# A four-stage transformer on eight cores: rotary weights prepared by GpSimd, a split weight fold and a moved copy in the first attention

## The chip, the cores and the metric

The kernel is one program on all 8 cores of one Trainium2 chip. Each core has five engines that run their own instruction queues in order: TensorE (PE, matrix products), VectorE (DVE), ScalarE (ACT), GpSimd (POOL) and SyncE (SP, which issues transfers). They wait for each other by semaphores that the kernel sets by hand. The metric is the device time in microseconds of the slowest core.

## The reference

Two transformer blocks on `x` of 4 x 512 x 256, each of the four stages followed by a residual sum and a layer norm. The change is in the first stage only, a latent attention with 16 heads:

```python
q = _rms_norm(x @ q_a_w, q_a_ln_w) @ q_b_w           # 256 -> 192 latents -> 16 heads x (128 + 64)
q_nope, q_rope = (q[..., :QK_NOPE], q[..., QK_NOPE:])
ckv = x @ kv_a_w
kv_c, k_rope = (ckv[..., :KV_LORA], ckv[..., KV_LORA:])
kv = _rms_norm(kv_c, kv_a_ln_w) @ kv_b_w             # 64 latents -> 16 heads x (128 keys + 128 values)
...
q_rope, k_rope = _apply_rope_interleave(q_rope, k_rope, cos, sin)
scores = jnp.einsum('bhqd,bhkd->bhqk', qf, kf) * scale   # qf, kf: nope and rope parts joined
scores = jnp.where(causal[None, None], scores, jnp.finfo(scores.dtype).min)
out = jnp.einsum('bhqk,bhkd->bhqd', jax.nn.softmax(scores, axis=-1), v)
return out.transpose(0, 2, 1, 3).reshape(B, T, H * V_HEAD) @ o_w
```

After it come a gated feed-forward with 8-bit weights, a plain attention with 16 heads of 16, and a feed-forward whose weights are first rounded to 4-bit floats.

## The kernel before, in words

Two cores share one batch row of 512 tokens (`TT` = 4 tiles of 128) and both compute its whole first stage. Keys are kept as their 64 latents, so the key weights are multiplied into the query weights once ("fold", `fold_weights(i)`, i = 0 to 3, four heads each: 12 small TensorE products). The products of TensorE round their inputs, so each weight is held as a high part (`w_hi`, rounded) and a low part (`w_lo`, what the rounding left). There are two kinds: the folded ones (index 0 of `w_hi`'s fourth dimension, `cut_fold` on ScalarE and `fold_low` on VectorE) and the rotary ones (index 1, from the loaded `wr`, `cut_rope` on ScalarE, `cut_rope_first` and `cut_rope_second` on VectorE). All are scaled by a norm weight per row, `lnq_s`. The latents of the queries likewise have `qn_hi` and `qn_lo`.

The heads are done in pairs, n = 0 to 7. For a pair TensorE makes the rotary queries (`fold_rope`, five products of 128x512) and the others (`fold_nope`, five more); VectorE rotates the first (`rope_start`, `rope_swapped`, `rope_sum`), ScalarE copies the second (`nope`). Then come the heads (n, 0) and (n, 1), each in three steps i of the causal rows: i = 0 the first two tiles of 128 queries (128 and 256 keys), i = 1 the third (384 keys), i = 2 the fourth (512 keys). One step runs through four engines: TensorE `scores`, VectorE `maxima` (mask and row maximum), ScalarE `exps` (exponential and row sum), VectorE `inverses`, GpSimd the product of the probabilities with the inverse (L523); one head later TensorE transposes them (`transpose_probs`), and a copy takes the result out of its bank to `pT`: ScalarE for i = 0, VectorE for i = 1 and 2 (L1410, `copy_probs`). With two such banks, a transposition waits for the copy two before it. `contexts` multiplies by the values when both heads of a pair are there.

The order on each engine is written out by hand; nothing is planned at build time. Around the change it is: in the start, SyncE issues all loads at once in the order of their use, the rotary weights of pairs 0 and 1 first (L457), those of pairs 2 to 7 later (L463). TensorE runs warming products (`keep_warm`, `WARM` at the start, `GAPS` between steps) whose results nobody reads. GpSimd also issues the loads of the 8-bit codes after the first head (L528) and casts those codes in 24 pieces between heads (L515). In the last kernel stage `keep_busy` multiplies a bf16 copy of a constant, which GpSimd makes in two casts (L508, L531).

## Time and profile before

| | |
|---|---|
| median of 2 runs | 240.4 us (239.22 and 241.59) |
| the profiled execution, slowest core | 240.61 us |
| span of its slowest core (core 6), first to last instruction | 238.8 us |
| spans of the eight cores | 235.8 to 238.8 us |
| busy, TensorE / VectorE / ScalarE / GpSimd | 224.4 / 179.2 / 131.7 / 122.4 us |
| chain that ended last, TensorE / VectorE / ScalarE / GpSimd | 67% / 12% / 9% / 1% |

The page is one execution of the slowest core. Times count from the start of its span. A timeline merges neighbours of one line: start, duration, engine, line, operation, what it writes and reads, form, count, and in brackets how long the engine stood idle before and who released it. The clock figure is the granted clock of TensorE as a share of 2.4 GHz; its lower level is 1.2 GHz, 0.5. A busy TensorE at the lower clock does half the work. The first attention runs from the start of the span to about 145 us.

### The profile page before, as it was taken

The page shows a single profiled execution, that of the slowest core. Times are in us where ns is not written, and L with a number is a line of the kernel's source. Part 1 is how long each engine was busy: PE and PEld are TensorE (multiplying, and loading weights), DVE is VectorE, ACT ScalarE, POOL GpSimd, SP SyncE. Part 2 cuts the span into 40 slices and gives each one's busy share as a digit, 9 for nine tenths or more (in the row PEclk, how much of TensorE's full clock was granted, in tenths as well). Part 3 has the DMA queues.
Part 4 walks back from the last instruction along what each step waited for, and adds up shares of the span by engine and source line. Part 5 has one row for each costly group of instructions (what it writes and reads, how often), then busy time and mean ns, then how long its engine had stood idle before and what let it go on. Part 6 is the DMA issues. An engine that isn't in the chain of part 4 may idle for free.

```text
span 238.8 us, 4325 instructions; the slowest of 8 cores (235.8 to 238.8 us)
## 1 busy us (share of the span) xinstructions
PE 224.4 (94%) x1436; PEld 160.1 (67%) x1436; DVE 179.2 (75%) x505; ACT 131.7 (55%) x367; POOL 122.4 (51%) x126
## 2 busy tenths in 40 slices
PE   7999987999999999999999999999898998899992
PEld 2667754667666665666566689999775675667592
DVE  1278799675986999999985968769768677976544
ACT  2274646265382919283836134555776678780594
POOL 1020146456696887868695001401189999962400
PEclk9999996799999999999999999999999999999999
DMA  6989999704041000004540000000000000000001
GB/s 169 176 252 289 219 330 358 211 0 155 21 110 70 1 0 4 0 3 42 49 130 3 0 0 0 3 1 4 0 0 0 3 0 0 3 1 4 0 3 44
DMA packets 13766, 15.86 MB, mean 66 GB/s; under 512 B 9520, under 2 KB 10416, under 8 KB 13104
## 3 DMA queue, kind: packets, MB, share of 16 engines
q1 hardware_dynamic: 13168, 12.42, 20.3%
q0 software_dynamic: 432, 3.15, 4.1%
q8 instruction: 12, 0.20, 0.3%
q14 instruction: 10, 0.08, 0.1%
q10 hardware_dynamic: 144, 0.01, 0.1%
HBM read 15.32 MB, written 0.26 MB: 65 GB/s over the span
## 4 chain that ended last, share of the span: by engine, by line
PE 67%; DVE 12%; ACT 9%; issue 4%; DMA 4%; SPq 2%; POOL 1%; ACTq 0%; DVEq 0%
PE banks L689 11%; PE banks L835 8%; PE banks L721 8%; PE banks L703 7%; PE banks L740 5%; PE banks L850 5%; DMA consts<-in_consts 4%; ACT arena L1225 4%; PE banks L935 3%; PE banks L650 2%; PE banks L956 2%; PE banks L732 2%; ACT arena L1052 2%; PE banks L909 2%; PE banks L974 1%
## 5 line engine op out<-in xcount | busy, mean ns | idle before, releaser
L523 POOL TENSOR_TENSOR arena<-arena 128x128 f32<-128x128 f32 (+1 forms) x64 | 47.7, 759 | 39.4 <-DVE arena L1419 39.0
L1052 ACT ACTIVATE arena<-banks 128x512 f32<-128x512 f32 (+3 forms) x80 | 37.2, 487 | 51.2 <-PE banks L703 33.5
L689 PE MATMUL banks<-arena 128*128 128x128 f32 (+3 forms) x128 | 43.8, 448 | 1.0 <-ACT arena L1052 1.0
L1128 ACT ACTIVATE arena<-banks,arena 128x128 f32<-128x128 f32 (+1 forms) x64 | 33.6, 531 | 12.2 <-DVE arena L1402 12.2
L1402 DVE CUSTOM_DVE_ANT_0 banks<-banks,res 128x128 f32<-128x128 f32 (+1 forms) x64 | 30.6, 500 | 10.2 <-PE banks L689 10.0
L703 PEld LDWEIGHTS banks<-consts,arena 128*128 128x128 f32 x160 | 19.6, 145 | 20.2 <-issue 11.9
L703 PE MATMUL banks<-consts,arena 128*128 128x128 f32 x160 | 27.3, 288 | 2.0 <-DVE arena L1410 1.0
L556 POOL TENSOR_TENSOR late<-late,arena 128x2048 f32<-128x2048 f32 x6 | 25.5, 4250 | 2.2 <-DVE x_tok L1330 1.9
L1631 DVE CUSTOM_DVE_ANT_0 banks<-banks,arena 128x256 f32<-128x256 f32 (+1 forms) x32 | 17.2, 580 | 7.9 <-PE banks L909 7.8
L515 POOL TENSOR_SCALAR arena_r<-arena_r 128x256 fp32r<-128x256 f32 x24 | 22.8, 964 | 0.1
L835 PE MATMUL banks<-arena_r 128*128 128x256 f32 x160 | 22.5, 286 | 0.0
L689 PEld LDWEIGHTS banks<-arena 128*128 128x128 f32 x128 | 19.3, 195 | 2.6 <-issue 1.7
L835 PEld LDWEIGHTS banks<-arena_r 128*128 128x128 f32 x160 | 20.5, 191 | 0.3 <-issue 0.2
L1410 DVE COPY arena<-banks 128x384 f32<-128x384 f32 (+1 forms) x32 | 19.3, 606 | 1.8 <-PE banks L703 1.6
L721 PE MATMUL banks<-arena 128*64 128x512 f32 (+3 forms) x128 | 19.0, 438 | 0.6 <-DVE arena L1410 0.4
L1225 ACT ACTIVATE arena<-banks,arena 128x256 f32<-128x256 f32 (+1 forms) x32 | 16.8, 582 | 1.7 <-DVE arena L1631 1.7
L721 PEld LDWEIGHTS banks<-arena 128*64 128x64 f32 x128 | 8.9, 136 | 11.5 <-issue 9.9
L850 PE MATMUL banks<-arena_r 128*128 128x256 f32 x96 | 15.0, 287 | 0.5 <-DVE arena_r L1558 0.5
L740 PE MATMUL banks<-arena 128*128 128x256 f32 x64 | 14.7, 381 | 0.0
L1184 ACT ACTIVATE arena<-banks,params 128x256 f32<-128x256 f32 x16 | 7.6, 475 | 11.2 <-PE banks L835 11.2
L909 PE MATMUL banks<-arena_r 32*128 32x256 f32 (+1 forms) x96 | 12.7, 367 | 1.0 <-DVE arena_r L1625 1.0
L1558 DVE TENSOR_TENSOR arena_r<-arena,arena_r 128x256 fp32r<-128x256 f32 x24 | 10.0, 419 | 4.8 <-ACT arena_r L1052 4.8
(160 smaller groups left out, 424.4 us busy)
## 6 DMA issues: line engine op xcount, KB each, us to landing
late<-in_owT SPq DMA_DIRECT2D x4, 512.0 KB, 16.7
late<-in_wqT SPq DMA_DIRECT2D x4, 384.0 KB, 9.9
arena<-in_wkvT SPq DMA_DIRECT2D x2, 512.0 KB, 11.0
arena_r<-in_gate_codes POOLq DMA_DIRECT2D x1, 1024.0 KB, 6.4
arena_r<-in_up_codes POOLq DMA_DIRECT2D x1, 1024.0 KB, 8.4
arena_r<-in_down_codes POOLq DMA_DIRECT2D x1, 1024.0 KB, 11.4
late<-in_fp_up SPq DMA_DIRECT2D x1, 1024.0 KB, 5.4
late<-in_fp_down SPq DMA_DIRECT2D x1, 1024.0 KB, 5.8
```

Of the source, the lines that this page charges most:

```text
L523: pool.tensor_tensor(probs_q, probs_q, weight[:, hh, q:q + 1].broadcast_to([P, PROBS[q]]), ALU.mult)\
L556: pool.tensor_tensor(blocks, blocks, by, op).then_inc(g.fp4_step[m], 1)
L689: last = pe.matmul(to[:, o:o + wide], qT[:, hh, q * P:(q + 1) * P], kT[:, hh, 0:wide], start=True, stop=True)
L703: last = pe.transpose(to[:, o:o + P], probs_of(hh, q)[:, j * P:(j + 1) * P], ident)
L721: last = pe.matmul(ctx_bank[LAT * hh:LAT * hh + LAT, j * P:T], kaug[:, j, 2 * LAT:3 * LAT], pT[hh][:, j * (PT_ROW + P):j * PT_ROW + T], st ...
L740: last = pe.matmul(out_banks[half][:, (t % 2) * D:(t % 2 + 1) * D], ctxT[:, c, t * P:(t + 1) * P], wvo[:, c, :], start=first, stop=end)
L835: last = pe.matmul(to, weights[:, k, i * P:(i + 1) * P], inputs[part][:, k, half * HALF:(half + 1) * HALF], start=(m == k == part == 0), s ...
L850: last = pe.matmul(to[:, t * D:(t + 1) * D], hidden[:, (u - lag) % BUFS, part, t * P:(t + 1) * P], downs[:, i, :], start=(halves == 2 and ...
L1052: copy = lambda to, src, scale=1.0: act.activation(to, src, ACT.Copy, scale=scale)
L1128: act.activation(probs_of(hh, q), scores_bank[i][:, QOFF[q]:QOFF[q] + wide], ACT.Exp, bias=nmax[:, hh, q:q + 1], scale=-1.0, accum_out=psu ...
L1225: act.activation(probs1_of(h, t), rows_of(h, t), ACT.Exp, bias=nmax1[:, h // 2 % 2, t, h % 2:h % 2 + 1], scale=-1.0, accum_out=total).then ...
L1402: dve.tensor_tensor_reduce(scores_bank[i][:, o:o + wide], scores_bank[i][:, o:o + wide], mask[:, TT * P - wide:TT * P], -1.0, -NEG, ALU.ad ...
```

## The change

- The rotary weights are scaled in place by GpSimd (`rope_scale`), in three pieces: pairs 0 and 1, pairs 2 and 3, pairs 4 to 7 (`ROPE_CUTS`). ScalarE then only rounds them (`rope_cut`), and GpSimd, not VectorE, makes the low parts (`rope_low`), the third piece behind the first head's probabilities and ahead of the loads of the codes.
- `fold_weights(1)` is done in two halves: heads 0 and 1 before the first query fold, heads 2 and 3 after it. `GAPS` goes from (5, 5) to (5, 2, 2).
- ScalarE's `cut_fold(1)` and VectorE's `fold_low(1)` move back, and ScalarE's cuts of all rotary pieces come ahead of the first exponentials, not between them.
- The middle copy of the transposed probabilities (i = 1, 16 in all) is ScalarE's, after its exponentials of that step.
- `cut_fold` of the later folds stands behind the next pair's query copy `nope`, not ahead of it.
- The bf16 copy of the constants is gone: `keep_busy` reads the same number of columns of the fp32 constants as bf16. Both casts on GpSimd and the waits for them go.

```diff
-WARM, GAPS, BUSY = 18, (5, 5), (9, 2, 5)
+WARM, GAPS, BUSY = 18, (5, 2, 2), (9, 2, 5)
...
+            def rope_scale(part):
+                of = slice(ROPE_CUTS[part], ROPE_CUTS[part + 1])
+                for k in range(2):
+                    pool.tensor_scalar(wr[:, k, of], wr[:, k, of], lnq_s[:, k:k + 1], None, ALU.mult).then_inc(g.rope_scaled, 1)
...
+            pool.wait_ge(g.lnq_scaled, 1)
+            pool.wait_ge(g.wr_loaded, 16)
+            rope_scale(0)
             pool.wait_ge(g.consts_loaded, 16)
             pool.tensor_copy(mask[:, (TT - 1) * P:TT * P], consts[:, C_CAUSAL:C_CAUSAL + P]).then_inc(g.mask_ready, 1)
-            pool.tensor_copy(consts_bf[:, 0:C_OWNROW], consts[:, 0:C_OWNROW]).then_inc(g.bf_ready, 1)
+
+            def rope_low(part):
+                of, low = slice(ROPE_CUTS[part], ROPE_CUTS[part + 1]), slice(QREST, P)
+                pool.wait_ge(g.rope_hi, 2 * part + 1)
+                pool.tensor_tensor(w_lo[:, of, 1, :], wr[:, 0, of], w_hi[:, of, 0, 1, :].bitcast(F32), ALU.subtract).then_inc(g.rope_lo, 1)
+                pool.wait_ge(g.rope_hi, 2 * part + 2)
+                pool.wait_ge(g.rope_lo, 2 * part + 1)
+                pool.tensor_tensor(w_hi[low, of, 1, 1, :], wr[low, 1, of], w_hi[low, of, 1, 1, :].bitcast(F32),
+                                   ALU.subtract).then_inc(g.rope_lo, 1)
+                pool.wait_ge(g.rope_lo, 2 * part + 2)
+
+            rope_low(0)
+            pool.wait_ge(g.rope_rest_loaded, 16)
+            rope_scale(1)
+            rope_scale(2)
+            rope_low(1)
...
                     if n == hh == 0:
+                        rope_low(2)
 
...
-            fold_weights(1)
+            fold_weights(1, (0, 1))
+            keep_warm(GAPS[1])
...
             fold_nope(0)
-            keep_warm(GAPS[1])
-
-            pe.wait_ge(g.bf_ready, 1)
+            fold_weights(1, (2, 3))
+            keep_warm(GAPS[2])
+
             pe.wait_ge(z.lat_a, 4)
...
+            def rope_cut(part):
+                of = slice(ROPE_CUTS[part], ROPE_CUTS[part + 1])
+                act.wait_ge(g.rope_scaled, 2 * part + 2)
+                for k in range(2):
+                    copy(w_hi[:, of, k, 1, :], wr[:, k, of]).then_inc(g.rope_hi, 1)
...
-            act.wait_ge(g.wr_loaded, 16)
-            for k in range(2):
-                cut_rope(slice(0, ROPE_FIRST), k)
             cut_fold(0)
+            rope_cut(0)
             latents_kept((0, 1))
-            cut_fold(1)
             latents_kept((2, 3))
...
+            cut_fold(1)
+            rope_cut(1)
+            rope_cut(2)
...
                         exps(n, hh, i)
-                        if n + hh == 0 and i < 2:
-                            act.wait_ge(g.rope_rest_loaded, 16)
-                            cut_rope(slice(ROPE_FIRST, NP), i)
...
+                        if i == 1 and n + hh:
+                            copy_second_probs(*((n, 0) if hh else (n - 1, 1)))
```

ScalarE's queue from the second weight fold's high part to the last exponential of head 0, before. L1052 is the copy helper, L1085 `cut_fold`, L1090 `cut_rope`, L1128 `exps`:

```order
L1085 ACTIVATE arena_r<-banks,lnq_s 128x2x128 [waits folded]
L1085 ACTIVATE arena_r<-banks,lnq_s 128x2x128
L1052 ACTIVATE arena<-banks 128x512 [waits mla_lat_T] x2
L1052 ACTIVATE arena<-banks 64x512 [waits mla_n_out] x2
L1128 ACTIVATE arena<-banks,arena 128x128 [waits mla_maxed]
L1128 ACTIVATE arena<-banks,arena 128x256
L1090 ACTIVATE arena_r<-arena,lnq_s 128x6x128 [waits rope_rest_loaded]
L1128 ACTIVATE arena<-banks,arena 128x384 [waits mla_maxed]
L1090 ACTIVATE arena_r<-arena,lnq_s 128x6x128 [waits rope_rest_loaded]
L1128 ACTIVATE arena<-banks,arena 128x512 [waits mla_maxed]
```

and now, with the helper at L1074, `cut_fold` at L1107 and `exps` at L1153:

```order
L1074 ACTIVATE arena<-banks 64x512 [waits mla_n_out] x2
L1107 ACTIVATE arena_r<-banks,lnq_s 128x2x128 [waits folded]
L1107 ACTIVATE arena_r<-banks,lnq_s 128x2x128
L1074 ACTIVATE arena_r<-arena 128x2x128 [waits rope_scaled]
L1074 ACTIVATE arena_r<-arena 128x2x128
L1074 ACTIVATE arena_r<-arena 128x4x128 [waits rope_scaled]
L1074 ACTIVATE arena_r<-arena 128x4x128
L1153 ACTIVATE arena<-banks,arena 128x128 [waits mla_maxed]
L1153 ACTIVATE arena<-banks,arena 128x256
L1153 ACTIVATE arena<-banks,arena 128x384 [waits mla_maxed]
L1153 ACTIVATE arena<-banks,arena 128x512 [waits mla_maxed]
```

The cuts of 128x6x128 stood between exponentials; now `cut_fold(1)` and four rotary cuts stand ahead of them all, and wait for `rope_scaled`.

GpSimd's queue from the mask's copy to the first product of head 1, before (L523 weights the probabilities):

```order
L507 COPY res<-consts 128x128 [waits consts_loaded]
L508 CAST consts_bf<-consts 128x256
L523 ISA
L523 TENSOR_TENSOR arena<-arena 128x128 [waits mla_inverted]
L523 TENSOR_TENSOR arena<-arena 128x256 [waits mla_inverted]
L523 TENSOR_TENSOR arena<-arena 128x384 [waits mla_inverted]
L523 TENSOR_TENSOR arena<-arena 128x512 [waits mla_inverted]
L528 DMA arena_r<-in_gate_codes 128x2048
L528 DMA arena_r<-in_up_codes 128x2048
L528 DMA arena_r<-in_down_codes 128x2048
L523 TENSOR_TENSOR arena<-arena 128x128 [waits mla_inverted]
```

and now, from the scaling of the second piece (L502 `rope_scale`, L518 and L521 `rope_low`, L544 the weighting):

```order
L502 TENSOR_SCALAR arena<-arena,lnq_s 128x256 [waits rope_rest_loaded,rope_lo]
L502 TENSOR_SCALAR arena<-arena,lnq_s 128x256
L502 TENSOR_SCALAR arena<-arena,lnq_s 128x512 x2
L518 TENSOR_TENSOR arena_r<-arena,arena_r 128x2x128 [waits rope_hi]
L521 TENSOR_TENSOR arena_r<-arena,arena_r 64x2x128 [waits rope_lo,rope_hi]
L544 TENSOR_TENSOR arena<-arena 128x128 [waits mla_inverted,rope_lo]
L544 TENSOR_TENSOR arena<-arena 128x256 [waits mla_inverted]
L544 TENSOR_TENSOR arena<-arena 128x384 [waits mla_inverted]
L544 TENSOR_TENSOR arena<-arena 128x512 [waits mla_inverted]
L518 TENSOR_TENSOR arena_r<-arena,arena_r 128x4x128 [waits rope_hi]
L521 TENSOR_TENSOR arena_r<-arena,arena_r 64x4x128 [waits rope_lo,rope_hi]
L550 DMA arena_r<-in_gate_codes 128x2048 [waits rope_lo]
```

Six operations now stand ahead of head 0's four products, and two more between these and the loads of the codes.

## Rows read from the trace of the kernel before

**Rows 1.** Windows, core 6: busy us per engine, (x instructions), TensorE clock, DMA.
```profile
35.00:45.00 10.00, 7.92 (x27) 4.99 (x27) 8.41 (x26) 6.20 (x20) 6.57 (x10) 0.66 1.00 329
45.00:110.00 65.00, 64.78 (x370) 41.66 (x369) 55.37 (x173) 36.84 (x121) 47.95 (x60) 1.00 0.13 39
110.00:131.00 21.00, 19.99 (x114) 13.18 (x113) 16.27 (x53) 10.61 (x36) 15.65 (x20) 1.00 0.37 59
```

**Rows 2.** Cores: span and mean granted TensorE clock.
```profile
core 1: 237.2 us, clock 1.000
...
core 6: 238.8 us, clock 0.986
```

**Rows 3.** Timeline, core 6, TensorE: start, us, line, form [idle before <-releaser].
```profile
17.43 2.59 PE L650 MATMUL banks<-arena,late 128*128 128x64 f32 x24
...
23.26 1.25 PE L614 MATMUL banks<-res 128*128 128x512 bf16 x5
24.46 2.40 PE L689 MATMUL banks<-arena 128*128 128x128 f32 x8
...
34.81 0.66 PE L703 MATMUL banks<-consts,arena 128*128 128x128 f32 x4 [0.35 <-POOL arena L523]
36.52 0.89 PE L689 MATMUL banks<-arena 128*128 128x128 f32 x4 [1.05 <-ACT arena L1052]
38.45 0.87 PE L703 MATMUL banks<-consts,arena 128*128 128x128 f32 x3 [1.04 <-DVE arena L1410]
...
46.32 0.82 PE L689 MATMUL banks<-arena 128*128 128x128 f32 x4
```

**Rows 4.** Timeline, core 1, TensorE, same stretch.
```profile
36.77 0.89 PE L689 MATMUL banks<-arena 128*128 128x128 f32 x4 [1.05 <-ACT arena L1052]
38.70 0.52 PE L703 MATMUL banks<-consts,arena 128*128 128x128 f32 x3 [1.04 <-DVE arena L1410]
...
40.69 0.54 PE L703 MATMUL banks<-consts,arena 128*128 128x128 f32 x3 [0.82 <-POOL arena L523]
...
44.67 0.82 PE L689 MATMUL banks<-arena 128*128 128x128 f32 x4
```

**Rows 5.** Timeline, core 6, ScalarE.
```profile
15.67 0.91 ACT L1090 ACTIVATE arena_r<-arena,lnq_s 128x256 fp32r<-128x256 f32 x2 [1.13 <-DMA arena<-in_wr]
...
26.82 0.37 ACT L1128 ACTIVATE arena<-banks,arena 128x128 f32<-128x128 f32 x1 [2.16 <-DVE arena L1402]
...
29.02 0.94 ACT L1090 ACTIVATE arena_r<-arena,lnq_s 128x768 fp32r<-128x768 f32 x1
```

**Rows 6.** Timeline, core 6, VectorE.
```profile
28.61 1.20 DVE L1384 SCALAR_TENSOR_TENSOR arena_r<-arena,lnq_s,arena_r 128x768 fp32r<-128x768 f32 x1 [0.67 <-ACT arena_r L1090]
...
30.53 1.69 DVE L1389 SCALAR_TENSOR_TENSOR arena_r<-arena,lnq_s,arena_r 64x768 fp32r<-64x768 f32 x1
```

**Rows 7.** Source view, core 6: the second transfer of rotary weights.
```profile
L463 SPq DMA_DIRECT2D arena<-in_wr x1: 857/857/857, 13.5 to 13.5; - x1
...
DMA to landing us min/median/max: 9.6/9.6/9.6
```

**Rows 8.** The same view of core 1.
```profile
L463 SPq DMA_DIRECT2D arena<-in_wr x1: 780/780/780, 12.6 to 12.6; - x1
...
DMA to landing us min/median/max: 9.0/9.0/9.0
```

**Rows 9.** Page, costliest groups: busy, mean ns of one, idle before.
```profile
L515 POOL TENSOR_SCALAR arena_r<-arena_r 128x256 fp32r<-128x256 f32 x24 | 22.8, 964 | 0.1
...
L1410 DVE COPY arena<-banks 128x384 f32<-128x384 f32 (+1 forms) x32 | 19.3, 606 | 1.8 <-PE banks L703 1.6
```

**Rows 10.** Timeline, core 6, GpSimd.
```profile
33.72 1.04 POOL L523 TENSOR_TENSOR arena<-arena 128x512 f32<-128x512 f32 x1 [2.32 <-DVE arena L1419]
...
36.02 0.56 POOL L528 DMA_DIRECT2D arena_r<-in_down_codes  x1
36.90 0.96 POOL L523 TENSOR_TENSOR arena<-arena 128x128 f32<-128x128 f32 x2 [0.31 <-DVE arena L1419]
```

More of the change, by code:

```diff
@@ L44 @@
 ROPE_FIRST = 2
+ROPE_CUTS = (0, 2, 4, NP)
 FOLD_FIRST = 2
@@ L618, in keep_busy @@
                 for _ in range(products):
-                    pe.matmul(bank[2][:, 0:4 * P], ident_bf, consts_bf[:, 0:4 * P], start=True, stop=True)
+                    pe.matmul(bank[2][:, 0:4 * P], busy_bf[:, 0:P], busy_bf, start=True, stop=True)
             z = m1
@@ L641, in latents_T, with fold_weights @@
                     last.then_inc(z.lat_T, 1)
-            def fold_weights(i):
+            def fold_weights(i, heads=range(GH)):
                 pe.wait_ge(g.wq_loaded[i], 16)
-                for h in range(GH):
+                for h in heads:
                     for rows, k, of in ((slice(0, P), 0, slice(0, P)), (slice(0, QREST), 1, slice(P, QL)),
@@ L651, in fold_weights @@
                                          wkvT[:, 0, GH * i + h, :], start=True, stop=True)
-                last.then_inc(g.folded, 1)
+                if heads[-1] == GH - 1:
+                    last.then_inc(g.folded, 1)
             pe.wait_ge(g.wk_loaded, 16)
@@ L673, in fold_rope @@
                 pe.wait_ge(g.fold_lo, 2 * (n // 2 + 1))
-                pe.wait_ge(g.rope_lo, 2 if n < ROPE_FIRST else 4)
+                pe.wait_ge(g.rope_lo, 2 * ROPE_CUTS.index(max(c for c in ROPE_CUTS if c <= n)) + 2)
                 fold_queries(fold_bank, n, 1).then_inc(z.r_out, 1)
@@ L1155, in _ @@
                             nope(n + 1, 0)
+                        if i == 0 and (n, hh) in ((0, 1), (2, 0)):
+                            cut_fold(FOLD_FIRST + n // 2)
+                        if i == 1 and n + hh:
+                            copy_second_probs(*((n, 0) if hh else (n - 1, 1)))
                         if n and hh and i == 1:
@@ L1518, in _ @@
                             inverses(n, hh, i - 1)
-                        if i and n + hh == 0:
-                            (cut_rope_first, cut_rope_second)[i - 1](slice(ROPE_FIRST, NP), i + 2)
+                        if i == 2 and n + hh == 0:
+                            fold_low(1)
                         if i == 1 and (n, hh) in ((0, 1), (2, 0)):
@@ L1528, in _ @@
                                 rope_sum(n + 1, 1)
-                        if i and n + hh:
+                        if i == 2 and n + hh:
                             copy_probs(*last, i)
@@ L1538, in _ @@
             inverses(NP - 1, 1, 2)
-            for i in (1, 2):
-                copy_probs(NP - 1, 1, i)
+            copy_probs(NP - 1, 1, 2)
             fp4_scales()
```

31 lines of the change are left out of this document (8 added, 23 removed).

## The prediction

> **What bounds the kernel now.** I read the windows first. From 45 to 110 us TensorE is busy 64.78 of 65 us at full clock [rows 1]: the eight head pairs are bound by TensorE, and ScalarE (36.84 us busy) and VectorE (55.37) follow it. Work that moves between those two there is worth nothing by itself. The weak places are either side. From 35 to 45 us TensorE is busy 7.92 of 10 us at a mean granted clock of 0.66; from 110 to 131 us it loses 1.01 us. The list of cores says that the clock is a matter of the core: core 6, the slowest, has mean clock 0.986 and core 1 has 1.000 [rows 2].
>
> TensorE's timeline of core 6 shows the weak place whole [rows 3]: 0.35 us idle before the last transposes of head 0 (for GpSimd's weighted probabilities), 1.05 us before the scores of pair 1 (for ScalarE's L1052 copy of the queries), 1.04 us before the first transposes of head 1 (for VectorE's L1410 middle copy), 2.44 us in all; behind them the work runs at the lower of the clock's two levels, 1.2 GHz, until about 44 us. Core 1 has the same waits and a fourth of 0.82 us for GpSimd, and keeps 2.4 GHz [rows 4]. From the scores of pair 1 to those of pair 1's second head core 6 takes 46.32 - 36.52 = 9.80 us, core 1 takes 44.67 - 36.77 = 7.90 us. So the lower clock costs 1.90 us where it falls. All that this change could win here on core 6 is 2.44 + 1.90 = 4.3 us, 1.8% of the span.
>
> Why these waits? VectorE spends 1.20 + 1.69 = 2.89 us on the low parts of the rotary weights of pairs 2 to 7 in the middle of head 0 [rows 6], ScalarE 2 x 0.94 us on their high parts between two exponentials [rows 5], and the low parts of the second weight fold (two operations with a third of the elements of the one of 1.20 us; 0.5 each, an estimate from it) stand ahead of the first maxima.
>
> **The change, part by part** (clock of core 6 unless said).
>
> First query fold. ScalarE's copies of the normalised latents now stand behind a rotary cut that waits for GpSimd's two scalings. The weights landed when ScalarE began at 15.67 [rows 5]. No row shows a scaling by a column of factors on GpSimd; the nearest is the L515 TENSOR_SCALAR of the same 128x256, mean 0.964 us [rows 9], so two end at 17.6, the cut (0.91 us a pair) at 18.5, the latents 1 us later; before, all of it ended about 18.3. VectorE has lost two operations there and does the low parts of the latents late, at 20.3 instead of 19.7. TensorE meanwhile has half of the second weight fold (half of the 2.59 us from 17.43, 1.3, [rows 3]) and two warming products; it idles about 1 us and starts the first fold at 20.3, 0.35 late.
>
> First scores. Between the second part of the query fold and the scores stood five warming products, 1.20 us (23.26 to 24.46, [rows 3]); now 1.3 us of weight fold and two products, 0.5 us. With the 0.35 the scores start at 25.4, not 24.46: 0.9 late. VectorE reaches its maxima no later than before, since the fold's low parts (1.0 us) no longer stand ahead of them.
>
> First exponentials. The new wait: ScalarE now does the second fold's high part and all remaining rotary cuts ahead of them. The half fold ends at 24.9; its cut costs a pair of 128x256, 0.91, the rotary cut of pairs 2 and 3 another 0.91, that of pairs 4 to 7 two of 128x512, between 0.46 (128x256) and 0.94 (128x768) each [rows 5], I take 0.7: ready at 28.1 against 26.82 [rows 5]. But only if GpSimd has scaled by then: the rest of the weights landed at 13.5 + 9.6 = 23.1 on core 6 [rows 7] and at 12.6 + 9.0 = 21.6 on core 1 [rows 8]. Two of 0.964 and two of 128x512, each between 0.96 and 1.93 us; I take 1.3, since the two-input product of that width took 1.04 [rows 10]. That is 4.5 us: 27.6 on core 6, 26.1 on core 1. On core 1 ScalarE itself sets the start (1.2 late); on core 6 GpSimd does (29.0, 2.2 late).
>
> Gain behind them. VectorE entered the next pair's rotation at 32.22, the end of its 1.69 us operation [rows 6], 5.40 us after the first exponential began. Of that 2.89 us of low parts go, and the second fold's 1.0 comes in (it now stands behind the third maxima): 3.5, or 2.8 if the 0.67 us that VectorE waited for ScalarE's cut [rows 6] goes too. I take 3.1. From 28.1 that is 31.2, 1.0 us ahead on core 1's pattern; from 29.0 it is 32.1, 0.1 ahead on core 6.
>
> Where it goes. GpSimd finishes the weighting of head 0 (34.76 before, [rows 10]) at 33.8 or 34.7. Then come two low products for pairs 4 to 7, 1.04 us each by the nearest row, 2.2 with the wait between them, and only behind them the three transfers of the codes, which hold GpSimd 36.58 - 34.76 = 1.8 us [rows 10], and the first two products of head 1, 0.96 [rows 10]. The first transposes of head 1 can then start at 33.8 + 2.2 + 1.8 + 1.0 = 38.8 against 38.45 [rows 3]: the wait for VectorE's copy has turned into one for GpSimd. ScalarE's middle copy costs TensorE nothing there: after 0.9 us of exponentials it is ready by about 37.8. On core 6 the start is 39.7, 1.2 late. The next transposes waited 0.82 us for GpSimd on core 1 [rows 4], because VectorE's reciprocal was late; now it is early, so they follow at 39.9 in place of 40.69 - 0.23 = 40.45. **Start of the steady part: 0.6 us earlier on core 1's pattern, 0.9 to 1.2 later on core 6's**, whose late landing is the worse of the two.
>
> Here stands the rule that speaks against the move. The two-input product of 128x512 took 1.04 us on GpSimd, VectorE's 128x768 took 1.20, so 0.8 for that width: a ratio of 1.3. The Trainium skill (GPSIMD Engine Reference, 4.1 Engine selection) tells to keep elementwise work on VectorE, as GpSimd is about twice as slow with two inputs. By it the pair of low products would cost 3.2 and not 2.1.
>
> The steady part and its end. 16 middle copies leave VectorE (two forms in L1410, mean 0.606, the shorter below it, [rows 9]) for ScalarE, some 9 us. Under TensorE's cover (rows 1: 0.22 us idle in 65) that is nothing. In the last two pairs TensorE idles 1.01 us [rows 1]: VectorE is one middle copy earlier (0.55, an estimate under the 0.606), but the last exponentials stand as much later behind ScalarE's, and they release the reciprocal: zero, between a gain of 0.9 and a loss of 1.0. The two bf16 casts on GpSimd are gone from idle stretches: zero, covered by GpSimd's idle time; without that cover at most L515's 0.964 us each.
>
> **Sum.** -0.6 on the common pattern; the profiled execution took 240.61 (its span 238.8 and 1.8 around it), so **240.0 us**, 0.4 under the median of 240.4. The cover of that size: a core as late as 6 gives +0.9, 241.5.
>
> **The rivals.**
> Stalls gone: if GpSimd's 128x512 scalings and products cost little (0.96 or less) and no wait follows, core 6 sheds 2.44 and, with no gap, the 1.90 of the lower clock, less the 0.9 of the late scores: 240.6 - 3.4 = 237.2. For it: VectorE's load in head 0 falls by two thirds. Against: the three transfers and two products stand in one queue ahead of head 1.
> GpSimd late (the slower side): place, the scalings of pairs 2 to 7 ahead of the first exponentials. At 1.93 for each wide one they end at 23.1 + 1.93 + 3.86 = 28.9, ScalarE's at 0.94 each at 30.8, 4.0 late; less the 1.9 shed by VectorE the chain is 2.1 late, head 1's transposes 3.4, the steady part 2.5: 243.1. It decides once GpSimd ends the scalings after about 27.6. For it: four GpSimd operations on ScalarE's way and a TensorE gap of over 3 us, in which the clock may fall on all cores. Against: landings are 1.5 us earlier on core 1.
> Twice the price: if a wide low product costs twice VectorE's 0.8, 3.2 for the pair in place of 2.1, head 1 starts 1.1 later than summed and the steady part 0.5 to 1.1 later: 241.0. For it: a strided output that no GpSimd row here has; against, the 1.04 of [rows 10]. (This is what the skill's rule above would give.)
> Tail: ScalarE's 16 copies delay the last exponentials with no return, 240.6 - 0.6 + 1.0 = 241.0.
> Changed nothing at all, because the gap merely moves and the clock falls as often as now: inside the forecast.
>
> **How the numbers follow.** Forecast 0.50 (its own range 239.0 to 241.5), stalls gone 0.24, GpSimd late 0.14, twice the price 0.07, tail 0.05. Leaving out the lower third of the second case and most of the third leaves about 8 in 10 between 236.9 and 242.2. Two per cent, about what a measurement of this kernel tells from no change, is 4.8 us: faster than 235.6 asks for more than all the idle and clock loss found here, 0.04; slower than 245.2 asks for more than the late case, 0.03; within, 0.93.
>
> **What would show it.** Right: scores of pair 0 near 25.4; exponentials behind ScalarE's wide cuts at 28 to 29 us; the wait before head 1's first transposes laid to GpSimd, 2 us or so, and none on L1410's middle copy; no gap from there to 110 us. Wrong: scalings of 128x512 far from 1.3 us; wide low products over 1.5; exponentials waiting for GpSimd on every core; TensorE idle before contexts or transposes in the steady part for ScalarE's copy; all cores at clock 1.000 in 35 to 45 us, which would give the second case.

## The result, and the profile after

The changed kernel takes 245.1 us in the median of its undisturbed executions (244.46 to 246.72), the kernel before 240.2 in those of the same series (239.22 to 241.59). The ratio is 1.021, with a 95% interval of 1.016 to 1.025: slower, by about 5 us. The forecast was 240.0, its range 236.9 to 242.2. It was wrong.

In many executions the cores of one or two pairs, or of a whole die, ran at a mean granted clock of 0.81 to 0.88 and took 254 us or more whatever the kernel, so that where few executions had all eight cores undisturbed I compare the median span of the "undisturbed cores", those above a mean clock of 0.95. For the changed kernel it is 240.95 us (90 cores); for the kernel before it was 237.85, 237.3, 237.7 and 237.4 on the four occasions on which experiments ran beside it. So a typical core lost 3.1 to 3.6 us; the slowest of eight, which is the metric, lost somewhat more.

The list of cores, changed kernel, as [rows 2] are of the kernel before (there every core lay between 235.8 and 238.8):

```profile
core 1: 244.4 us, clock 0.983
...
core 3: 244.9 us, clock 0.975
...
core 7: 238.2 us, clock 0.995
```

The windows of core 3, the slowest, with the columns of [rows 1]:

```profile
35.00:45.00 10.00, 6.94 (x49) 5.02 (x49) 9.30 (x26) 4.97 (x17) 8.30 (x10) 1.00 0.27 97
45.00:110.00 65.00, 63.43 (x353) 40.42 (x352) 48.60 (x151) 37.57 (x126) 44.19 (x57) 0.97 0.21 77
```

What to see: the steady part, 64.78 of 65 us busy before, now has 1.57 us idle. And the weak place from 35 to 45 us has not been mended: 3.06 us idle at full clock.

Where the idle time lies, from the timeline of TensorE, core 3 (columns as in [rows 3]):

```profile
44.34 0.55 PE L726 MATMUL banks<-consts,arena 128*128 128x128 f32 x3 [3.06 <-POOL arena L544]
...
57.92 2.33 PE L671 MATMUL banks<-arena,late 128*128 128x64 f32 x20 [0.39 <-ACT arena L1074]
...
72.33 0.87 PE L755 MATMUL banks<-late,arena 128*64 128x256 f32 x6 [0.39 <-ACT arena L1074]
...
110.99 1.08 PE L755 MATMUL banks<-late,arena 128*64 128x256 f32 x8 [0.39 <-ACT arena L1074]
```

Two things stand there. Before head 1's first transposes VectorE's wait of 1.04 us [rows 3] has become one of 3.06 us for GpSimd; on the eight cores it is 3.06 to 3.38. It takes the place of several shorter ones: from the first scores to the steady part TensorE is idle for 2.44 to 3.29 us before (2.9 in the mean of the cores), and for 3.06 to 4.94 now (3.7). And five waits of 0.39 us that the kernel before does not have, 1.95 us in all and the same on every core, lie ahead of a fold of weights (L671) and the four folds of values (L755; two of them are shown). L1074 is now the line of every plain copy of ScalarE.

A table by landmarks of TensorE, medians over the eight cores of the two profiled executions, in us. (Pair 0 to steady: from the first scores of pair 0 to the rotary fold of pair 2.)

| stretch | before | after | difference |
|---|---|---|---|
| start to the first transposes of latents | 16.3 | 16.7 | +0.4 |
| to the first query fold | 3.32 | 3.3 | 0 |
| to the first scores of pair 0 | 4.51 | 4.93 | +0.4 |
| pair 0 to steady | 18.4 | 19.5 | +1.1 |
| steady part, to the first output product | 76.1 | 77.8 | +1.7 |
| output products, to the first feed-forward product | 24.5 | 24.35 | -0.2 |
| to the end | 94.3 | 94.2 | 0 |

The steady part is 1.7 us longer by 1.95 us of waits. The fourth line is a sum of a gain and a greater loss. The first line is the loads: on cores 1 and 3 TensorE waits 1.60 and 1.13 us for the constants and gets to the latents at 19.29 and 18.92, against 17.38 at the latest before. That also happened in a version of the kernel before (experiment e4_copy_only, below), so I do not count it to the change; it does tell why the slowest core lies further from the others in this profiled execution.

GpSimd's timeline on core 0, where nothing was late, tells the fourth line:

```profile
19.95 5.19 POOL L502 TENSOR_SCALAR arena<-arena,lnq_s 128x256 f32<-128x256 f32 x4 [1.43 <-DMA arena<-in_wr]
...
30.40 1.04 POOL L544 TENSOR_TENSOR arena<-arena 128x512 f32<-128x512 f32 x1 [1.17 <-DVE arena L1437]
31.40 1.72 POOL L518 TENSOR_TENSOR arena_r<-arena,arena_r 128x512 fp32r<-128x512 f32 x1
33.27 1.54 POOL L521 TENSOR_TENSOR arena_r<-arena,arena_r 64x512 fp32r<-64x512 f32 x1
35.13 0.79 POOL L550 DMA_DIRECT2D arena_r<-in_gate_codes  x1 [0.32 <-POOL arena_r L521]
35.92 0.56 POOL L550 DMA_DIRECT2D arena_r<-in_up_codes  x1
36.46 0.56 POOL L550 DMA_DIRECT2D arena_r<-in_down_codes  x1
37.08 2.75 POOL L544 TENSOR_TENSOR arena<-arena 128x128 f32<-128x128 f32 x4
```

Core 0's first scores stand at 23.92, and head 0's last weighting ends at 31.44, 7.5 us later. Before, on core 6, that was 24.46 to 34.76, 10.3 us [rows 3, 10]: VectorE is free of its 2.89 us of low parts and the gain is there, 2.8 us on this core, 2.0 in the median of the eight. But then come the wide low products (31.40 to 34.81, 3.4 us), 0.32 us of GpSimd's own wait, and the issues of the three loads (35.13 to 37.02). The first product of head 1 starts at 37.08, and TensorE goes on at 38.10. From the end of head 0's weighting to there it is 6.65 us on every core. So where nothing is late, gain and queue nearly cancel: 14.1 to 14.2 us from the first scores to head 1's first transposes on three cores, where the kernel before takes 13.98 on all eight. On the other five the scalings of the second transfer end late, the exponentials begin 3.1 to 4.6 us after the scores in place of 2.36, and the stretch takes 14.9 to 16.5 us.

From head 1's transposes to the steady part the clock decides. Windows of this stretch with the columns of [rows 1], the kernel before, cores 1 and 6:

```profile
38.70:42.28 3.58, 2.76 (x14) 1.62 (x15) 3.11 (x13) 2.86 (x10) 2.22 (x2) 1.00 1.03 293
...
38.45:43.54 5.09, 5.09 (x14) 2.98 (x15) 4.14 (x15) 3.33 (x11) 3.19 (x4) 0.50 1.07 378
```

and the changed kernel, cores 7 and 0:

```profile
39.26:41.83 2.57, 2.57 (x14) 1.73 (x15) 1.26 (x6) 1.99 (x9) 2.07 (x3) 1.00 1.06 418
...
38.10:43.13 5.03, 5.03 (x14) 3.18 (x15) 1.45 (x6) 2.41 (x9) 2.70 (x4) 0.50 1.06 422
```

At full clock the stretch falls from 3.58 to 2.57 us, since GpSimd's wait of 0.82 in it is gone. But a stretch at the lower level (1.2 GHz), which begins near the end of the long wait, lies on seven of the eight cores now and on five before. Over all eight cores the mean is 4.3 us in both kernels: 0.7 of it is the price of the lower clock before, 1.8 now, against the cores at full clock (before there are three of them, now one).

### The profile page after: what moved, and what is told of

It is laid out like the page before. It is cut to its first block, busy times and chain, and to the rows that moved or that the text cites. A ratio compares the mean times of both kernels' runs of the same rounds, so it can differ in the third digit from the quotient of the medians.

```text
span 244.9 us, 4336 instructions; the slowest of 8 cores (238.2 to 244.9 us)
## 1 busy us (share of the span) xinstructions
PE 225.9 (92%) x1435; PEld 160.7 (66%) x1435; DVE 171.1 (70%) x485; ACT 136.9 (56%) x385; POOL 133.3 (54%) x136
## 4 chain that ended last, share of the span: by engine, by line
PE 59%; ACT 16%; DVE 7%; issue 6%; DMA 5%; POOL 4%; SPq 2%; ACTq 0%; DVEq 0%; POOLq 0%
PE banks L858 8%; PE banks L744 8%; PE banks L712 6%; PE banks L763 5%; PE banks L726 5%; ACT arena L1153 5%; DMA arena<-in_wr 5%; PE banks L873 4%; ACT arena L1074 4%; ACT arena L1255 4%; PE banks L957 3%; PE banks L978 2%; PE banks L755 2%; PE banks L687 2%; PE banks L931 2%
## 5 line engine op out<-in xcount | busy, mean ns | idle before, releaser
L1074 ACT ACTIVATE arena<-banks 128x384 f32<-128x384 f32 (+4 forms) x96 | 44.5, 490 | 57.4 <-PE banks L726 37.7
L544 POOL TENSOR_TENSOR arena<-arena 128x128 f32<-128x128 f32 (+1 forms) x64 | 47.1, 751 | 27.8 <-DVE arena L1437 27.1
L1153 ACT ACTIVATE arena<-banks,arena 128x128 f32<-128x128 f32 (+1 forms) x64 | 33.9, 538 | 4.7 <-DVE arena L1420 4.7
L726 PEld LDWEIGHTS banks<-consts,arena 128*128 128x128 f32 x160 | 19.5, 144 | 21.5 <-issue 11.5
L726 PE MATMUL banks<-consts,arena 128*128 128x128 f32 x160 | 26.6, 282 | 3.5 <-POOL arena L544 3.5
L502 POOL TENSOR_SCALAR arena<-arena,lnq_s 128x256 f32<-128x256 f32 (+1 forms) x6 | 7.0, 1186 | 20.0 <-DMA arena<-in_wr 20.0
L1074 ACT ACTIVATE arena_r<-arena 128x256 fp32r<-128x256 f32 (+1 forms) x30 | 12.2, 425 | 3.3 <-POOL arena L502 3.0
## 6 DMA issues: line engine op xcount, KB each, us to landing
arena<-in_wkvT SPq DMA_DIRECT2D x2, 512.0 KB, 12.4
```

Source lines behind the costliest of these rows:

```text
L544: pool.tensor_tensor(probs_q, probs_q, weight[:, hh, q:q + 1].broadcast_to([P, PROBS[q]]), ALU.mult)\
L726: last = pe.transpose(to[:, o:o + P], probs_of(hh, q)[:, j * P:(j + 1) * P], ident)
L1074: copy = lambda to, src, scale=1.0: act.activation(to, src, ACT.Copy, scale=scale)
L1153: act.activation(probs_of(hh, q), scores_bank[i][:, QOFF[q]:QOFF[q] + wide], ACT.Exp, bias=nmax[:, hh, q:q + 1], scale=-1.0, accum_out=psu ...
```

## The experiments

Theory A: the five waits come from the place of ScalarE's middle copy ahead of its copy of the contexts, for which TensorE waits. Theory B: the wait ahead of head 1 is GpSimd's queue, a plain sum in which the wide low products have most of the weight. Rivals: that the time went to the clock, to the late loads, to the scalings ahead of the exponentials, or to the split of the second weight fold.

**e1_ctx_first.** The contexts' copy ahead of the middle copy:

```diff
-                        if i == 1 and n + hh:
-                            copy_second_probs(*((n, 0) if hh else (n - 1, 1)))
                         if n and hh and i == 1:
                             contexts_kept(n - 1)
+                        if i == 1 and n + hh:
+                            copy_second_probs(*((n, 0) if hh else (n - 1, 1)))
```

> The changed kernel with one swap on ScalarE: the copy of a pair's contexts stands ahead of the middle copy of the probabilities, not behind it. Theory A (ScalarE's queue): the five TensorE waits of 0.39 us for the contexts' copy in pairs 2 to 6 vanish; from the rotary fold of pair 2 to the first output product the cores take 76.0 us in place of 77.8, and the kernel is 1.8 to 2.0 us faster than the change, near 243.3, 1.2% over the kernel before. Rival (ScalarE is simply too full with the copy): the wait moves to the transposes of the next head, and the stretch stays at 77.8. The wait of 3.1 to 3.4 us for GpSimd ahead of head 1's first transposes stays either way.

Undisturbed cores 239.4 us against 240.95 (the latter come from another occasion, as in all comparisons with the change below; the kernel before was 237.3 to 237.85 on all of them), one whole execution 243.72. TensorE's idle time in the steady part fell from 1.95 to 0.48 us on all eight cores (the 0.39s are gone). The wait ahead of head 1 stayed at 3.14 to 3.38. From the start of the steady part to the first output product it is 76.2 us in place of 77.8. Theory A holds, and its price is 1.5 us, a little under the 1.8 to 2.0 that was expected: 0.48 us of waiting has moved to the last pair.

**e2_low_late.** The wide low products moved from the end of head 0 behind the products of head (1,0); pair 4 needs them much later:

```diff
                     if n == hh == 0:
-                        rope_low(2)
...
                     if n == 1 and not hh:
+                        rope_low(2)
                         pool.wait_ge(g.consts_rest, 16)
```

> The changed kernel with the two wide low products of pairs 4 to 7 moved on GpSimd from behind head 0's probabilities to behind the first head of pair 1, after the loads of the codes. Theory B (GpSimd's queue): head 1's first transposes start 3.3 + 0.3 us earlier as far as GpSimd goes, so their wait falls from 3.1 to 3.4 us to under 1 us, what is left being ScalarE's middle copy; with the gap the lower clock behind it goes on most cores (1.5 to 1.9 us each): 2.5 to 4.5 us faster than the change, 241 to 242.5. Rival C (the late scalings ahead of the first exponentials set that point, GpSimd's second wait only hides another): the gap shrinks by less than 1.5 us and the time by under 1.5 us. The five waits of 0.39 us stay.

Undisturbed cores 237.7 against 240.95. TensorE's timeline of core 1:

```profile
36.18 0.52 PE L726 MATMUL banks<-consts,arena 128*128 128x128 f32 x3 [0.72 <-ACT arena L1074]
38.38 0.54 PE L726 MATMUL banks<-consts,arena 128*128 128x128 f32 x3 [1.04 <-POOL arena L544]
```

The wait of 3.1 to 3.4 us is now 0.72 us on three of the four undisturbed cores, laid to ScalarE (0.80 on the fourth), and a second one of 1.04 us for GpSimd stands behind it. From the first scores to head 1's transposes it is now 11.8 us (up to 12.4 on the others), where the kernel before needed 13.98 and the change 14.1 to 16.5. Where the exponentials begin equally late, 3.1 us after the scores, it is 11.8 here and 14.9 in the change: 3.1 us are those of the wide products and the waits with them. No undisturbed core has a stretch at the lower clock around head 1, and the part from there to the steady part takes 3.8 us, 0.5 less than the change's median. The 1.95 us of the steady part stay. Theory B holds, at 3.2 us. On this core GpSimd did the same pair of wide products later in 1.74 and 1.54 us, and nobody waited for it.

**e3_both and e10_both_again.** Both edits.

> Both moves together. If A and B are both whole causes the gains add: 1.9 + 2.5 to 4.5, 238.8 to 241.0, level with or just under the kernel before (240.4). If one is a cover for the other, the sum is less than either's parts by over 1 us.

> The version with two mends once more (contexts' copy first, wide low products late), for an interval against the kernel before. Theory: 0.99 of the kernel before (238 to 239.5 us beside 241), since its undisturbed cores were 2 us shorter. Rival (that was the luck of one chip): between 0.995 and 1.005.

Undisturbed cores 235.6 us the first time and 235.7 the second, beside 237.85 and 237.7 of the kernel before: the two gains (1.5 and 3.2) add, with 5.3 us under the change, and the version is 2.0 to 2.2 us under the kernel before on a typical core. All of TensorE's idle time on core 6 of the second run from 28 to 130 us:

```profile
35.55 0.52 PE L726 MATMUL banks<-consts,arena 128*128 128x128 f32 x3 [0.72 <-ACT arena L1074]
37.75 0.55 PE L726 MATMUL banks<-consts,arena 128*128 128x128 f32 x3 [1.03 <-POOL arena L544]
112.89 0.52 PE L726 MATMUL banks<-consts,arena 128*128 128x128 f32 x3 [0.48 <-ACT arena L1074]
123.52 0.52 PE L726 MATMUL banks<-consts,arena 128*128 128x128 f32 x3 [0.75 <-ACT arena L1074]
```

Whole undisturbed executions were 239.05, and then 239.73, 242.15 and 242.69, beside 241.33 and 242.98, and then a single one of 245.12. That is too few for an interval; the ratio of 0.99 that was expected is supported by the cores (38 and 54 of them on the second occasion), not by a verdict on the metric. Part of the gain is the clock's: a stretch at the lower level around head 1 is on one of eight cores in the second profile and on two of six in the first, where the kernel before has five of eight.

**e4_copy_only.** The kernel before with one thing of the change: the middle copy on ScalarE, ahead of the contexts' copy.

```diff
+            def copy_second_probs(n, hh):
+                act.wait_ge(z.probs_T, 6 * n + 3 * hh + 2)
+                to = pT[hh][:, 2 * P:2 * P + 3 * PT_ROW].rearrange("p (j c) -> p j c", c=PT_ROW)[:, :, 0:P]
+                copy(to, pT_bank[(3 * hh + 1) % 2][:, 0:3 * P].rearrange("p (j c) -> p j c", c=P)).then_inc(z.pT_copied[1], 1)
...
+                        if i == 1 and n + hh:
+                            copy_second_probs(*((n, 0) if hh else (n - 1, 1)))
                         if n and hh and i == 1:
                             contexts_kept(n - 1)
...
-                        if i and n + hh:
+                        if i == 2 and n + hh:
                             copy_probs(*last, i)
```

> The kernel before with only the middle copy moved to ScalarE, ahead of the contexts' copy as in the change. Theory A: about five waits of 0.39 us or less appear in pairs 2 to 6, 1.3 to 2.0 us slower than the kernel before in the steady part, while in head 1 the wait of 1.04 us on VectorE's middle copy gets shorter by up to 0.5: 241.3 to 242.3. Rival (the copy is harmless by itself and the 0.39 us come from the order of the second query copy and the fold's cut): no change, 240.4 within 0.5.

Undisturbed cores 239.35 against 237.85, 1.5 us slower, and the five waits of 0.39 us stand in the trace of a kernel that has nothing else of the change (core 0, three of the five lines):

```profile
49.58 2.59 PE L650 MATMUL banks<-arena,late 128*128 128x64 f32 x24 [0.39 <-ACT arena L1052]
64.00 1.08 PE L732 MATMUL banks<-late,arena 128*64 128x256 f32 x8 [0.39 <-ACT arena L1052]
...
102.70 1.08 PE L732 MATMUL banks<-late,arena 128*64 128x256 f32 x8 [0.39 <-ACT arena L1052]
...
117.13 0.52 PE L703 MATMUL banks<-consts,arena 128*128 128x128 f32 x3 [0.75 <-DVE arena L1418]
```

The 1.5 us is a balance. The steady part is 2.4 us longer in the median, by these five waits and by new ones in the last pair (0.75 us for VectorE, the last line). From the first scores to head 1's transposes it is 12.8 to 13.5 us in place of 13.98, as its wait for VectorE's middle copy of 1.04 us has become one of 0.55.

Its core 2 took 246.3 us at a mean clock of 0.967. TensorE stood 2.48 us for the constants before the latents (18.23), and 10.3 us from 18.6 on ran at the lower level. So late loads and an early loss of clock behind them occur without the rest of the change.

**e6_codes_late.** The change, with only the three code loads moved behind GpSimd's first products of head 1:

```diff
                     if n == hh == 0:
                         rope_low(2)
+                    if n == 0 and hh:
                         for m, name in enumerate(("gate_codes", "up_codes", "down_codes")):
                             pool.dma_start(codes[m], w[name]).then_inc(g.ints_loaded[m], 16)
```

> The changed kernel with only the three loads of the codes moved on GpSimd from ahead of head 1's products to behind them; the wide low products stay ahead. If GpSimd's queue is a plain sum of what stands in it, the wait ahead of head 1's first transposes falls by the 1.95 us of the three issues (and the 0.3 ahead of them), from 3.1 to 3.4 to 1.0 to 1.4 us. Rival (the wide products alone set it and the issues run beside): it stays above 2.8.

The wait ahead of head 1 fell from 3.1 to 3.4 us to 0.89 to 1.20, still GpSimd's; undisturbed cores 237.6 beside 237.3 of the kernel before, ratio 1.003 (0.998 to 1.008). It takes a like amount out of the queue as e2 does, 2.2 instead of 3.4 us, and gains about as much. For head 1's start GpSimd's queue is a sum, and any item of it may be moved. The gain is 3.3 us for 2.2 of waiting. The rest is the clock as far as the profiles show: only two cores of this kernel have a stretch at the lower level around head 1, in the change seven of eight, and from head 1's transposes to the steady part it is 3.3 us in the median in place of 4.3 (4.55 and 5.12 on the two). Why the lower level comes more rarely was not tried.

**e9_all_three and e11_before_codes_late.** The loads moved in the version with two mends, and in the kernel before (the same two lines).

> The changed kernel with all three mends that have been tried one at a time: the contexts' copy ahead of the middle copy, the wide low products behind the first products of head (1,0), and the three code loads behind the first products of head 1 in place of ahead of them. Theory (GpSimd's queue ahead of head 1 is a plain sum, and what is left of the wait there is now ScalarE's middle copy): the wait before head 1's first transposes stays at 0.5 to 0.8 us, laid to ScalarE; undisturbed cores within 0.5 us of the version with two mends on the same chip (235.6 before), and 2 us or more under the kernel before. Rival (the 1.9 us of issues still hold up GpSimd's first products of head 1, and TensorE waits for them elsewhere): cores 1 us or more under the version with two mends.

> The kernel before with one edit: the three code loads behind GpSimd's first products of head 1. Theory (in the kernel before head 1's first transposes wait for VectorE's middle copy, not for GpSimd): the wait of 1.04 us laid to VectorE stays, undisturbed cores within 0.5 us of the kernel before (237.5). Rival (the issues share in the weak place of the kernel before too): the later wait for GpSimd, 0.8 us, goes and the cores are 0.7 us or more shorter.

Neither moves anything: undisturbed cores 236.05 beside 235.7 with two mends, and 237.6 beside 237.7 of the kernel before. In the first the wait ahead of head 1 is 0.72 to 0.81, as expected, but TensorE idles 1.02 in place of 0.48 us in the steady part on four of the six undisturbed cores. In the second the wait of 1.03 us for VectorE's middle copy stays on all eight cores. The issues cost only where GpSimd is last.

**e5_wide_late.** With both mends, the whole treatment of pairs 4 to 7 late: GpSimd scales behind the products of head 1, ScalarE cuts in head (1,0). This asks what the scalings ahead of the first exponentials cost.

```diff
             rope_scale(1)
-            rope_scale(2)
             rope_low(1)
...
+                    if n == 0 and hh:
+                        rope_scale(2)
...
             rope_cut(1)
-            rope_cut(2)
...
+                        if i == 0 and (n, hh) == (1, 0):
+                            rope_cut(2)
```

> Both moves (contexts' copy first, wide low products late) and, besides, the scaling and the rounding of pairs 4 to 7 taken out of the way of the first exponentials: GpSimd scales them behind head 1's products, ScalarE rounds them in the first head of pair 1. Theory (the late scalings cost only where the second transfer lands late): on the cores where both moves alone took 12.2 us and more from the first scores of pair 0 to head 1's first transposes the stretch falls to 11.7 or less, on the others by 0 to 0.5; median core 0.2 to 0.6 us faster than with both moves, near 235.2. Rival (they set the chain of head 0 everywhere): 1.2 us or more faster on every core.

The exponentials no longer wait, and from the first scores to head 1's transposes it is 11.7 us on every core, the late ones too. Yet undisturbed cores take 238.35 us, 2.7 more than with two mends, and the ratio to the kernel before is 1.006 (1.000 to 1.013): the expectation missed. TensorE's idle time in the steady part is 1.5 to 3.2 us on the eight cores. Three timelines of core 6 say why. TensorE's:

```profile
44.73 1.73 PE L745 MATMUL banks<-arena 128*64 128x512 f32 x8 [2.12 <-DVE arena L1430]
```

ScalarE's, the cut of the wide piece:

```profile
41.98 1.15 ACT L1075 ACTIVATE arena_r<-arena 128x512 fp32r<-128x512 f32 x2 [2.66 <-POOL arena L502]
```

GpSimd's, the scaling behind the products of head 1:

```profile
38.84 3.11 POOL L502 TENSOR_SCALAR arena<-arena,lnq_s 128x512 f32<-128x512 f32 x2
```

GpSimd's scaling (3.11 us) ended at 41.95, and ScalarE stood 2.66 us in front of its exponentials for it. VectorE's reciprocal and its copy of transposed probabilities (L1430) followed late, and TensorE lost 2.12 us before the first contexts of this core. I had put a waiting instruction ahead of exponentials, which is what the change itself does.

**e12_wide_later.** The same, with ScalarE's cut and GpSimd's low products one head later, in (1,1).

> The kernel with the wide pieces of the rotary weights (pairs 4 to 7) late, with one thing moved: ScalarE's cut of them and GpSimd's low products go from head (1,0) to head (1,1), one head later; GpSimd's scaling stays behind the products of head 1. Theory (the earlier form of it lost 2.7 us because ScalarE stood 2.66 us in front of exponentials, waiting for GpSimd's scaling, and only for that): that wait and TensorE's wait of 2.12 us ahead of the first contexts go, idle time of TensorE from the steady part to the first output product falls from 2.6 to 0.5 to 1.1 us, and undisturbed cores are at 235.3 to 236.2, 1.5 us or more under the kernel before on the same chip. Rival (moving the wide work into the steady part costs GpSimd or ScalarE about as much wherever it is put): cores stay at 237.5 or above.

The waits of 2.66 and 2.12 us are gone, and TensorE's idle time in the steady part is 1.20 us on each of the six undisturbed cores. Of that 0.72 is new, one wait before scores at 48 to 50 us, laid to nothing that the trace shows. Undisturbed cores are at 236.65 (46 cores) beside 237.4: better than e5 by 1.7, but short of the 235.3 to 236.2 that was expected, and not better than the version with two mends. So the place was the cause of most of e5's loss, and a rest of about 1 us against the version with two mends stays unexplained.

**e7_fold_whole.** With both mends, the second weight fold in one piece again, five products of warming behind it:

```diff
-WARM, GAPS, BUSY = 18, (5, 2, 2), (9, 2, 5)
+WARM, GAPS, BUSY = 18, (5, 0, 5), (9, 2, 5)
...
-            fold_weights(1, (0, 1))
-            keep_warm(GAPS[1])
+            fold_weights(1)
```

> Both moves, and the second weight fold whole ahead of the first query fold as in the kernel before, with five warming products ahead of the first scores. From the first query fold to the first scores 4.5 us as before, in place of 4.85; from the latents' transposes to the query fold 3.2 to 3.3, as now. 0.3 us faster than both moves if only the order of TensorE's work there counts. Rival (the split fills a wait for the latents that GpSimd causes): the query fold starts later by what is saved, no difference.

Undisturbed cores 236.35 (24 of them, several with late loads: first transposes at 18.7 to 18.8 on three of six in the profile), the others there at 234.2 to 234.8, beside 234.1 to 235.3 of most like cores with two mends. The expected 0.3 us can't be told in so few cores; a loss of 3 us from the split fold would show, and there is none.

**e8_first_back.** e5 with the first piece (pairs 0 and 1) back on ScalarE and VectorE:

```diff
-            pool.wait_ge(g.wr_loaded, 16)
-            rope_scale(0)
...
-            rope_low(0)
...
+            act.wait_ge(g.wr_loaded, 16)
+            for k in range(2):
+                act.activation(w_hi[:, 0:ROPE_FIRST, k, 1, :], wr[:, k, 0:ROPE_FIRST], ACT.Copy, scale=lnq_s[:, k:k + 1]).then_inc(g.rope_hi, 1)
             cut_fold(0)
-            rope_cut(0)
```

> As the kernel with the wide scalings late, and the first piece (pairs 0 and 1) back on ScalarE and VectorE as before, GpSimd out of the start. The change's first piece on GpSimd made TensorE wait up to 0.6 us for the latents' low parts, behind a fold half and two warming products: gain 0.1 to 0.4 us ahead of the first query fold, and nothing behind it. Rival (GpSimd's first piece is free, hidden under the fold half): no difference.

238.3 us on undisturbed cores beside 238.35 of e5, ratio 1.008 (1.004 to 1.013) beside 1.006. The rival held: GpSimd's part in the first query fold costs nothing that can be measured.

Not tried one by one are the place of the later `cut_fold` behind `nope` and `keep_busy` on the fp32 constants. No wait in the steady part is laid to the first, and the part from the first feed-forward product to the end takes 94.2 us with the second and 94.3 without.

## Why the prediction was wrong

Step by step, with what the runs put in its place.

**ScalarE's middle copy: wrong, 1.95 us.** The step said "Under TensorE's cover (rows 1: 0.22 us idle in 65) that is nothing." It looked at how long TensorE was busy, and not at who waits for what stands behind the copy in ScalarE's queue. In the kernel `contexts_kept` stands right behind `copy_second_probs` (the edit of e1 shows both), and TensorE's weight and value folds wait for the contexts' copy. In ScalarE's timeline of core 3 the two are one group ahead of the fold at 72.33:

```profile
71.31 0.97 ACT L1074 ACTIVATE arena<-banks 128x384 f32<-128x384 f32 x2
```

The copy of 0.49 us pushes the other back, and 0.39 of it reached TensorE, five times. That 0.22 us idle in 65 meant the opposite of a cover: with TensorE full, every new wait is a loss in full. The order in the kernel and one duration would have given a bound, one copy for each fold that waits behind it: five times 0.5 us. Taken away, the waits gave back 1.5 us (e1). The prediction's list of what would show it wrong does name this sign, without a price or a chance.

**Wide low products: wrong size, 1.2 us.** Forecast 2.2 us for the pair, from the 1.04 us product of the same width [rows 10]. Measured 1.72 + 1.54, 3.4 with the time between, and 0.32 more of waiting behind them. The 1.04 us row was no bound. Its output isn't rounded to another type nor strided, as theirs is; that this makes the difference is argued, not tried. VectorE's own pair took 2.89 us at 768 columns, 1.93 at 512 by width (an estimate), so GpSimd's is 1.7 times as long.

By the rule of the Trainium skill that the prediction set against this row (GPSIMD Engine Reference, 4.1 Engine selection: about twice VectorE's time with two inputs) the pair was estimated at 3.2 us. The trace agrees for this pair, with 3.26 us of work. The prediction gave that case a chance of 0.07.

**The queue behind them: right in kind.** The wait for VectorE did turn into one for GpSimd. From the end of head 0's weighting to head 1's transposes the sum was 5.0 us; core 0 shows 38.10 - 31.44 = 6.7, and all eight agree, by the 1.2 of the products, the 0.32, and 0.1 of the issues. What was off by more is the wait that TensorE sees, 3.1 to 3.4 in place of about 2.

**Gain behind the exponentials: right.** Forecast 3.1 us off VectorE's way, and head 0's weighting to end 8.4 to 9.3 us after the first scores; it ends 7.4 to 9.8 after them, 8.3 in the median, where it was 10.3.

**First scores: loss too high.** Forecast 0.9 late; the stretch from the first fold to the scores grew by 0.35 to 0.4 us and the one before it not at all.

**Scalings: a little too short.** Four in 4.9 to 5.4 us, forecast 4.5; the pair for the first fold in 1.85 to 2.69, forecast 1.93. Where the second transfer lands in time (core 0) the first exponential starts 2.3 us after the scores, forecast 2.7. Where it lands late it is worse than forecast: on core 4 the scalings began at 21.77, ScalarE waited 2.28 us for them, and the exponentials began 4.6 us after the scores, forecast 3.6. This is why head 1's transposes come 14.1 us after the scores on core 3 and 16.5 on core 4. The case "GpSimd late" (243.1, 0.14) has this mechanism, and it costs 0.8 us in the median of the eight cores. It hurts by way of the queue: in the change each tenth of a late exponential reaches head 1, while with the wide products out of the way exponentials at 2.2 and at 3.1 us both give 11.8, and at 4.6 us 13.0 (e3, e10).

**Lower clock: left out of the sum.** The forecast has no term for it; the prediction let it fall "as often as now" in one case, and named it in another only as a chance. Stretches at the lower level that begin between 36 and 45 us are on five of eight cores before, on seven of eight after, and on two of six and one of eight in the two profiles with both mends. By the windows above they cost 0.7 us before and 1.8 after in the mean of the cores, so about 1.1 us more in these two executions.

**Tail: right.** The stretch of output products changed by -0.2 us.

Together: the forecast of -0.6 us for the start of the steady part became +1.1 on top of +0.4 for the scores, and the steady part's 0 became +1.7, and with the tail's -0.2 that is +3.0 on a typical core, 3.4 with the loads of that execution, against 3.1 to 3.6 between the medians of all undisturbed cores. Two rivals (wide products at twice the price, GpSimd late), the unpriced copy and the clock all came in, and the cases had them one at a time.

## What to carry to other kernels

When work is moved to an engine that is "covered", price it by what stands behind it in that engine's queue and who waits for that, also in a stretch where the bound engine is never idle; there each new wait of a few tenths repeats with the loop. Put moved work behind the last item that anyone waits for: two edits of place turned a loss of 3.1 to 3.6 us on a typical core into a gain of 2. If the only row for a price differs in output type or stride, take it as a lower bound, and let the cases of a forecast add up. Compare stretch by stretch at like clock, or a gain and the clock's loss behind it hide each other, as they did behind head 1.

## What the runs showed of the hardware

- The same low product on GpSimd (128x512, to the rounded type) took 1.72 us at the end of head 0, 1.75 in head (1,0) of e2, and 1.27 in head (1,1) of e12; the one on 64 partitions 1.54, 1.54 and 1.27. At 128x256 both took 0.73, on 128 as on 64 partitions. So the same instruction varies by a quarter with its place; the reason was not tried.
- Scaling a 128x512 tile by a column of factors took GpSimd 1.56 us (two in 3.11) in most places and up to 1.92 in the start, where a product of two such tiles took 1.04.
- Three loads issued by GpSimd hold its queue for 0.79 + 0.56 + 0.56 = 1.91 us, and that reached TensorE in full when GpSimd was last (moved away in e6, the wait fell by 2.2 us) and not at all when it wasn't (e11).
- Where the constants landed late and TensorE had stood idle before them (1.13 and 1.60 us in the change, 2.48 in e4), 3.5 to 10.3 us between 18 and 29 us ran at the lower level; these cores end 3 to 8 us behind the median of their execution.
- Around the end of a wait of 3.06 to 3.38 us (from 1.1 us before it to 0.9 us behind it) the granted clock fell to 0.5 on seven of eight cores in the change, and the same products from there to the steady part took 4.15 to 5.03 us in place of 2.57.
